# Moving four VectorE steps of a windowed top-k attention loop to ScalarE and GpSimd

## What was changed

On VectorE the loop keeps the top-k alone. LN2's mean and variance come from ScalarE: `accum_out` on the copy to X1, and on a Square of the centred row. The context is copied from PSUM by ScalarE and scaled on GpSimd by RR, the refined reciprocal of the denominator, which is one GpSimd product more. The Hebbian branch handles two pairs at once (256 columns), with its gate as Sign and Relu on ScalarE. ScalarE's order changes; TensorE's order changes only in that the norms come on even pairs.

```diff
 # GpSimd
 def refined(k):
     ...
+    need(pool, newton_step, 5 * k + 2)
+    g.tensor_tensor(RR[:], RD[:], ND[:, 1], ALU.mult).then_inc(newton_step, 1)
 def scaled(k):
-    g.tensor_tensor(CR[:], CN[:], ND[:, 1], ALU.mult).then_inc(newton_step, 1)
+    g.tensor_tensor(CR[:], CN[:], RR[:], ALU.mult).then_inc(newton_step, 1)
 def hebbian(k):
-    need(pool, gate_ready, k + 1)
-    need(pool, qh_copied, k + 1)
-    need(pool, o_ready, k)
-    g.tensor_tensor(G[:], G0[:], QH[:], ALU.mult).then_inc(heb_ready, 1)
+    need(pool, invq_ready, k // 2 + 1)
+    g.tensor_tensor(QI[:], QH[:], IQ[:], ALU.mult).then_inc(unit_heb, 1)
+    need(pool, unit_heb, k // 2 + 1)
+    need(pool, gate_ready, k // 2 + 1)
+    g.tensor_tensor(G[:], QI[:], open_gate[:], ALU.mult).then_inc(heb_ready, 1)
 def body(i, e):
-    hebbian(i)
+    if e == 0:
+        hebbian(i)
 # ScalarE
 def denominator(k):
-    need(act, den_summed, k + 1)
+    need(act, context_ready, k + 1)
+    need(act, newton_step, 5 * k - 1)
     a.activation(LD[:], pD, ACT.Ln, bias=eps[:, 1:2]).then_inc(lnden_ready, 1)
+    a.activation(CN[:], pC, ACT.Copy).then_inc(cn_ready, 1)
     ...
 def query_norm(k):
     a.activation(LQ[:], pN, ACT.Ln, bias=eps[:, 2:3]).then_inc(lnq_ready, 1)
+    a.activation(above[:], pN, ACT.Sign, bias=eps[:, 3:4]).then_inc(above_ready, 1)
     a.activation(QH[:], pH, ACT.Copy, scale=0.1).then_inc(qh_copied, 1)
+def query_gate(k):
     a.activation(IQ[:], LQ[:], ACT.Exp, scale=-0.5).then_inc(invq_ready, 1)
+    a.activation(open_gate[:], above[:], ACT.Relu).then_inc(gate_ready, 1)
+def centre(k):
+    a.activation(minus_mean[:], sum2[:], ACT.Copy, scale=-1.0 / D).then_inc(minus_mean_ready, 1)
+def spread(k):
+    a.activation(squared2[:], X1[:], ACT.Square, bias=minus_mean[:], accum_out=spread2[:]).then_inc(spread2_ready, 1)
+def ln_spread(k):
+    a.activation(lnv2[:], spread2[:], ACT.Ln, bias=eps[:, 0:1], scale=1.0 / D).then_inc(lnv2_ready, 1)
 def residual(k):
-    a.activation(X1[:], pA, ACT.Copy).then_inc(x1_copied, 1)
+    a.activation(X1[:], pA, ACT.Copy, accum_out=sum2[:]).then_inc(x1_copied, 1)
 def body(i, e):
+    centre(i - 2)
+    scores(2 * i + 1, 1)
+    spread(i - 2)
+    ln_distance(2 * i, 0)
+    ln_spread(i - 2)
+    weights_t(i - 1, 1)
     rstd(i - 2)
+    distance(2 * i, 0)
     shift(i - 2)
+    influence(2 * i, 0)
     normed(i - 2)
-    ln_distance(2 * i, 0)
-    weights_t(i - 1, 1)
-    distance(2 * i, 0)
-    scores(2 * i + 1, 1)
-    influence(2 * i, 0)
+    denominator(i - 1)
     modulate(i - 2)
-    denominator(i - 1)
-    result(i - 2)
     ...
-    query_norm(i)
     if e == 0:
+        query_norm(i)
         values(i)
+    result(i - 2)
     scores(2 * i + 2, 0)
+    if e == 0:
+        query_gate(i)
+    weights_t(i, 0)
     ln_distance(2 * i + 1, 1)
-    weights_t(i, 0)
     distance(2 * i + 1, 1)
     residual(i - 1)
     influence(2 * i + 1, 1)
 # VectorE
 def end_group(n, u):
     ...
+    group_ready(n + 1)
     dve.sem_inc(group_taken)
-def normalise(k):
-    v.tensor_tensor(CN[:], pC, RD[:], ALU.mult).then_inc(cn_ready, 1)
-def gate(k):
-    v.scalar_tensor_tensor(G0[:], pN, 0.04, IQ[:], ALU.is_gt, ALU.mult).then_inc(gate_ready, 1)
-def moments(k):
-    v.bn_stats(stats2[:], X1[:]).then_inc(stats2_found, 1)
-def moments_out(k):
-    v.bn_aggr(mv2[:], stats2[:]).then_inc(mv2_ready, 1)
 # TensorE
 def context(i):
-    need(pe, gate_ready, i + 1)
+    need(pe, den_ready, i)
 def norms(k):
-    t.matmul(pN, co("same_head"), runs(Q2, column(k, e), [1, RUN]), start=True, stop=True)
+    t.matmul(pN, co("same_head"), Q2[:, cols], start=True, stop=True)
     ...
 def body(i, e):
     normed_t(i - 2)
     context(i - 1)
     feed_forward(i - 2)
-    norms(i, e)
     if e == 0:
+        norms(i)
         values(i)
```

More of the change, by code:

```diff
@@ L119, in build @@
         bb = sb("bb", [P, 2])
-        eps = sb("eps", [P, 3])
+        eps = sb("eps", [P, 4])
         HM2 = sb("HM2", [P, B, NH])
@@ L143, in build @@
         CR = sb("CR", [P, P])
[L144 to L148, removed]
+        RR = sb("RR", [P, P])
+        LQ = sb("LQ", [P, SUPER])
+        IQ = sb("IQ", [P, SUPER])
+        QH = sb("QH", [P, SUPER])
+        above = sb("above", [P, SUPER])
+        open_gate = sb("open_gate", [P, SUPER])
+        QI = sb("QI", [P, SUPER])
+        G = sb("G", [P, SUPER])
         CG = sb("CG", [P, P])
@@ L151, in build @@
         X1 = sb("X1", [P, D])
-        stats2 = sb("stats2", [P, 6])
-        mv2 = sb("mv2", [P, 2])
+        sum2 = sb("sum2", [P, 1])
+        squared2 = sb("squared2", [P, D])
+        spread2 = sb("spread2", [P, 1])
         lnv2 = sb("lnv2", [P, 1])
@@ L166, in build @@
         pC = bank[5][:, 0:P]
-        pD = bank[6][:, 3 * P:4 * P]
-        pN = bank[6][:, 0:P]
-        pH = bank[6][:, P:2 * P]
+        pD = bank[5][:, P:2 * P]
+        pN = bank[6][:, 0:SUPER]
+        pH = bank[6][:, SUPER:2 * SUPER]
         pA = bank[7][:, 0:P]
@@ L227, in build @@
         context_ready = sem("context_ready")
-        stats2_found = sem("stats2_found")
         top8_found = sem("top8_found")
@@ L241, in build @@
         qh_copied = sem("qh_copied")
+        above_ready = sem("above_ready")
         gate_ready = sem("gate_ready")
+        unit_heb = sem("unit_heb")
         heb_ready = sem("heb_ready")
@@ L247, in build @@
         x1_copied = sem("x1_copied")
-        mv2_ready = sem("mv2_ready")
+        spread2_ready = sem("spread2_ready")
         lnv2_ready = sem("lnv2_ready")
@@ L391, in refined @@
                     g.tensor_tensor(ND[:, 0], DEN[:], RD[:], ALU.mult).then_inc(newton_step, 1)
-                    need(pool, newton_step, 4 * k + 1)
+                    need(pool, newton_step, 5 * k + 1)
                     g.tensor_tensor(ND[:, 1], two[:, 0:1].to_broadcast([P, P]), ND[:, 0],
                                     ALU.subtract).then_inc(newton_step, 1)
+                    need(pool, newton_step, 5 * k + 2)
+                    g.tensor_tensor(RR[:], RD[:], ND[:, 1], ALU.mult).then_inc(newton_step, 1)
             def scaled(k):
                 if known(k, PAIRS):
-                    need(pool, newton_step, 4 * k + 2)
+                    need(pool, newton_step, 5 * k + 3)
                     need(pool, cn_ready, k + 1)
-                    g.tensor_tensor(CR[:], CN[:], ND[:, 1], ALU.mult).then_inc(newton_step, 1)
+                    g.tensor_tensor(CR[:], CN[:], RR[:], ALU.mult).then_inc(newton_step, 1)
             def gated(k, e):
                 if known(k, PAIRS):
[L406 to L409, removed]
+                    need(pool, newton_step, 5 * k + 4)
+                    need(pool, heb_ready, (k - e) // 2 + 1)
+                    by_run = G[:].rearrange("p (r e t) -> p r e t", e=2, t=RUN)
+                    g.tensor_tensor(CG[:].rearrange("p (r t) -> p r t", r=RUNS), CR[:].rearrange("p (r t) -> p r t", r=RUNS),
+                                    by_run[:, :, e, :], ALU.add).then_inc(newton_step, 1)
+                    need(pool, newton_step, 5 * k + 5)
                     need(pool, att_ready, k)
@@ L574, in query_norm @@
                 if known(k, PAIRS):
-                    need(act, norms_ready, k + 1)
+                    need(act, norms_ready, k // 2 + 1)
+                    need(act, heb_ready, k // 2)
                     a.activation(LQ[:], pN, ACT.Ln, bias=eps[:, 2:3]).then_inc(lnq_ready, 1)
+                    a.activation(above[:], pN, ACT.Sign, bias=eps[:, 3:4]).then_inc(above_ready, 1)
                     a.activation(QH[:], pH, ACT.Copy, scale=0.1).then_inc(qh_copied, 1)
-                    need(act, lnq_ready, k + 1)
+            def query_gate(k):
+                if known(k, PAIRS):
+                    need(act, lnq_ready, k // 2 + 1)
                     a.activation(IQ[:], LQ[:], ACT.Exp, scale=-0.5).then_inc(invq_ready, 1)
+                    need(act, above_ready, k // 2 + 1)
+                    a.activation(open_gate[:], above[:], ACT.Relu).then_inc(gate_ready, 1)
+            def centre(k):
+                if known(k, PAIRS):
+                    need(act, x1_copied, k + 1)
+                    a.activation(minus_mean[:], sum2[:], ACT.Copy, scale=-1.0 / D).then_inc(minus_mean_ready, 1)
+            def spread(k):
+                if known(k, PAIRS):
+                    need(act, minus_mean_ready, k + 1)
+                    a.activation(squared2[:], X1[:], ACT.Square, bias=minus_mean[:],
+                                 accum_out=spread2[:]).then_inc(spread2_ready, 1)
+            def ln_spread(k):
+                if known(k, PAIRS):
+                    need(act, spread2_ready, k + 1)
+                    a.activation(lnv2[:], spread2[:], ACT.Ln, bias=eps[:, 0:1], scale=1.0 / D).then_inc(lnv2_ready, 1)
             def rstd(k):
                 if known(k, PAIRS):
-                    need(act, mv2_ready, k + 1)
-                    a.activation(lnv2[:], mv2[:, 1:2], ACT.Ln, bias=eps[:, 0:1]).then_inc(lnv2_ready, 1)
```

(50 more changed lines are left out.)

## The computation

```
h = layernorm(x) * (1 + ca) + sa                        # x: 2 x 2048 x 128
q = relu(h @ enc_q);  v = relu(h @ enc_v)               # 8 heads of 16
for each head, each position, over its last 64 positions:
    dist = sqrt(sum((k - q)^2 * metric) + 1e-8)
    topd, idx = the 32 smallest distances
    infl = exp(-topd);  infl = infl / (sum(infl) + 1e-8)
    context = sum(infl * v[idx])
    gate = |q| > 0.2
    context = context + gate * 0.1 * (q / max(|q|, 1e-12)) @ (U @ V)     # the Hebbian branch
    o = q * context
x = x + ga * (o @ decoder)
x = x + gb * (real(ifft(fft(layernorm(x) * (1 + cb) + sb) @ w)) + bias)  # LN2, then the feed-forward
```

## Baseline

| | |
|---|---|
| time, median of 3 runs | 437.59 us (437.56 to 440.94) |
| profiled execution: time, span | 440.42 us, 438.6 us |
| DVE busy in the span | 396.3 us (90%) |
| PE, ACT, POOL busy | 319.3, 278.6, 248.4 us |
| DVE from 192 to 288 us | 91.21 of 96 us busy, 805 instructions (a pair has 100) |
| shares of the chain of waits that ended last | issue 37%, POOL 27%, PE 12%, DVE 8%, ACT 8% |
| DVE in the loop, mean of one: L828, L833, L816, L823 | 294, 165, 288, 281 ns |
| ACT in the loop, mean of one: L530 Ln, L536 Exp, L542 Exp | 508, 417, 425 ns |
| ACT in the loop, mean of one: L593 shift, L599 normed | 295, 493 ns |
| one GpSimd product of 128 x 128 (L391) | 456 ns |

### One profiled run, no edit

One profiled execution on the slowest core, in us unless ns is written; L12 is line 12 of the kernel. 1 busy time (PEld: TensorE's weight loads), 2 busy tenths in 40 slices (PEclk: granted clock), 3 DMA queues, 4 the chain that ended last, 5 costly groups with the idle time before them and its releaser, 6 DMA issues.

```text
span 438.6 us, 19531 instructions
## 1 busy us (share of the span) xinstructions
PE 319.3 (73%) x6138; PEld 219.8 (50%) x6138; DVE 396.3 (90%) x3340; ACT 278.6 (64%) x857; POOL 248.4 (57%) x405
## 2 busy tenths in 40 slices
PE   3847858787777777786868777778768687877744
PEld 3524536454545545464646454555546454545533
DVE  4998899999999999999999999999999999999960
ACT  2674556676666666666666667666667676666652
POOL 2245456656555666656656555666556656555542
PEclk9988699989898989899898989898999989898976
DMA  8210101101011111111110101111111101011000
GB/s 265 66 43 34 46 32 55 38 22 43 29 45 36 51 36 51 36 51 36 51 36 6 51 30 51 36 51 36 51 36 51 36 30 42 21 45 37 8 7 13
DMA packets 20947, 19.07 MB, mean 43 GB/s; under 512 B 1984, under 2 KB 20544, under 8 KB 20928
## 3 DMA queue, kind: packets, MB, share of 16 engines
q1 hardware_dynamic: 20352, 17.31, 11.7%
q10 hardware_dynamic: 576, 1.52, 1.0%
HBM read 3.62 MB, written 2.10 MB: 13 GB/s over the span
## 4 chain that ended last, share of the span: by engine, by line
issue 37%; POOL 27%; PE 12%; DVE 8%; ACT 8%; POOLq 4%; DMA 2%; SPq 0%; DVEq 0%; ACTq 0%
POOL A L365 7%; POOL Y L373 5%; POOL W L385 5%; PE bank L990 4%; PE bank L1030 3%; POOL O L411 3%; POOL ND L391 3%; POOL CG L408 3%; ACT Y L536 3%; DVE R L799 2%; DMA X<-x 2%; POOLq L265 2%; ACT Y L542 1%; POOLq L411 1%; POOLq L365 1%
## 5 line engine op out<-in xcount | busy, mean ns | idle before, releaser
L799 DVE MATCH_REPLACE8 R<-top,R 128x67 f32<-128x67 f32 x768 | 154.6, 214 | 0.0
L794 DVE MAX8 top<-R 128x8 f32<-128x67 f32 x768 | 117.1, 215 | 0.0
L365 POOL TENSOR_TENSOR A<-Q,HM 128x512 f32 (+1 forms) x64 | 68.5, 1071 | 3.6 <-DVE HM L697 3.6
L385 POOL TENSOR_TENSOR W<-Y,R 128x268 f32<-128x268 f32 x64 | 48.4, 756 | 37.8 <-ACT Y L542 33.8
L391 POOL TENSOR_TENSOR ND<-DEN,RD 128x128 f32<-128x128 f32 x32 | 14.6, 456 | 93.2 <-ACT DEN L570 93.2
L560 ACT ACTIVATE WT<-bank 128x512 f32<-128x512 f32 x64 | 37.8, 591 | 46.3 <-PE bank L990 46.2
L945 PE MATMUL bank<-KN,CO 128*32 128x268 f32 x512 | 49.5, 463 | 22.1 <-POOL A L365 17.2
L799 DVE MATCH_VALUE_LOAD R<-top,R 128x8 f32 x768 | 61.0, 79 | 0.0
L990 PE MATMUL bank<-CO,W 128*128 128x128 f32 x256 | 46.9, 314 | 9.3 <-POOL W L385 9.2
L799 DVE MATCH_REPLACE8 R<-first,S 128x67 f32<-128x67 f32 x256 | 51.5, 214 | 0.0
L951 PE MATMUL bank<-KQ,A 128*32 128x67 f32 x2048 | 50.7, 250 | 0.0
(11 more groups left out here) (123 smaller groups left out, 704.7 us busy)
## 6 DMA issues: line engine op xcount, KB each, us to landing
KQ<-Q SPq DMA_DIRECT2D x32, 160.0 KB, 2.1
KN<-QM SPq DMA_DIRECT2D x32, 160.0 KB, 2.1
HV<-HT SPq DMA_DIRECT2D x16, 160.0 KB, 2.1
X<-x SPq DMA_DIRECT2D x8, 256.0 KB, 7.8
out<-OUT SPq DMA_DIRECT2D x32, 64.0 KB, 1.5
CO<-consts ACTq DMA_DIRECT2D x1, 537.5 KB, 6.8
WE<-weights ACTq DMA_DIRECT2D x1, 449.0 KB, 4.6
WE<-weights ACTq DMA_DIRECT2D x1, 433.5 KB, 7.7
```

Of the source, the lines that this page charges most:

```text
L365: g.tensor_tensor(A[:, u].rearrange("p s k (h t) -> p (s k) h t", t=ROWS), q, m.to_broadcast([P, RUNS, NH, ROWS]), ALU.mult).then_inc(expa ...
L385: g.tensor_tensor(frame, Y[:, u], R[:, u], ALU.mult).then_inc(weights_ready, 1)
L794: v.max(found[:, k], src[:, u, k]).then_inc(top8_found, 1)
L799: v.match_replace(R[:, u, k], found[:, k], src[:, u, k], TAKEN).then_inc(marked, 1)
```

## A guess before measuring

The prediction took a ring across the in-order engines, about 11.9 us a pair, as the bound, not VectorE; its terms summed to some 3 us a pair, about 90 us on some 30 pairs: 526 us, 495 to 552 in 8 of 10 cases.

## Measured

The kernel now needs 36.8% more time.

The changed kernel took 601.06 us (median of 4 runs, 597.59 to 603.64) against 439.26 us before (median of 4; the table of before has the first three). The ratio is 1.368, 95% interval 1.357 to 1.379: slower by 162 us, or 5.1 us for each of the 32 pairs.

What follows compares the result with a forecast made beforehand.

Steps and rivals of the forecast that it cites:

- VectorE is hardly in the ring: Loop: the cycle across in-order engines, W to the next group pair's W, lasts about 11.9 us, with VectorE hardly in it.
- The context waits for XN2: +1.7 us a pair: WT to context: TensorE transposes XN2 first, now made after WT; about 2.3 us replace 0.63 us, +1.7 a pair.
- Ln behind WT: +0.5 us a pair: ScalarE, transposes to W: Ln of group 2i + 1 now stands behind WT, which waits for O; +0.5 us a pair.
- RR +0.5, CN and the whole context +0.35: Context to next W: one more GpSimd product +0.5 us; denominator waiting for whole context and sharing ScalarE with copy CN +0.35.
- The LN2 chain ahead of WT shortens: -0.2: W to WT on ScalarE: less LN2 work ahead of WT saves 0.2 us a pair, an estimate.
- The sum is some 3 us a pair, on some 30 pairs about 90 us: Whole loop: all lengthening and shortening terms together add some 3 us a pair, about 90 us over some 30 pairs.
- +0.85: Context to next W: +0.5 us for the extra GpSimd product and +0.35 for the denominator's wait and the copy CN.
- +0.3: Even pairs: norms of 256 columns, values and gate ahead of the next transposes and WT; about +0.3 us mean, an estimate.

## Review

### Why the prediction had the direction right and the size too small

The forecast was a slowdown to 526 us, and 601 us were measured. The main cause of the slowdown is ScalarE's new order. The loop does not run at VectorE's pace but at that of a ring through the in-order engines: the weights W on GpSimd, their transposes on TensorE, the copy WT on ScalarE, the context, the denominator, the next W, the product O, attention and transposes again, then Exp twice and W. The new order put ScalarE's LN2 result behind WT, while TensorE still transposes that result ahead of the context. With ScalarE's old order and all moved work kept, the kernel took 497.4 us instead of 601.1.

- "VectorE is hardly in the ring." Right: with four operations and a wait taken from it, VectorE stood still for 179 of 596 us, waiting for scores, where it had been 90% busy. The Trainium skill's page "Perfetto Trace Analysis", under "Identifying the Most-Contended Engine", takes the engine with the highest occupancy as the one to optimize first. This case's trace goes the other way: before, VectorE's share of the chain that ended last was 8%.
- "The context waits for XN2: +1.7 us a pair." Right as a step: from WT to the context took 0.64 us before and 2.34 us after. Putting the context ahead of that transpose on TensorE, and nothing else, brought 601.1 to 523.6 us. Moving only the last three LN2 steps behind WT in the kernel of before brought 439.4 to 494.7 us. That the size came out to the digit is luck: at the higher clock the step was +1.5.
- "Ln behind WT: +0.5 us a pair." Right: swapping the two back brought 601.1 to 583.9 us, 0.54 us a pair. The step from the transposes to W grew by 0.82, and by 0.62 where the clock was held up.
- "RR +0.5, CN and the whole context +0.35." Right in sum where the clock was high, by traces and not by a run of their own: from the context to the next W took 0.8 us more than before, and at the lower clock of the changed kernel 1.53 more. With the old order and the clock held up, 470.3 us are left against 438.2, the price of the moved work, GpSimd's new order and the useless matmuls together.
- "The LN2 chain ahead of WT shortens: -0.2." Wrong in sign as a mean, +0.14. In even pairs W to WT did shorten (2.02 us, before 2.59); in odd pairs it took 3.22 (before 2.37). There the copy of the scores, now at the head of ScalarE's body, waited 2.06 us for scores that TensorE could not yet make, since GpSimd had put two Hebbian products of 256 columns, and a wait of 2.35 us for their input from ScalarE, ahead of the expansion that feeds them. Ln and WT stood behind that copy. This is read from the trace; GpSimd's order was not undone. With ScalarE's old order and TensorE's gaps filled, W to WT took 2.19 us, 0.28 less than before: the chain did shorten, and the new order hid it.
- "The sum is some 3 us a pair, on some 30 pairs about 90 us." This is the step that failed: it was 5.1 us a pair. The sum had no term for TensorE's clock: every TensorE piece of the ring was priced at its duration before, when the granted clock was 0.93 in the loop. The longer ring left TensorE 62 to 64 us of work in 96 instead of 73, and the granted clock was 0.73 and then 0.63. The context's parts took 1.08 us each instead of 0.65 and 0.77, so that the +0.85 from the context to the next W became +1.53. The norms of 256 columns, values and scores ahead of the attention swelled too, so that their +0.3 became +0.94. With useless matmuls in TensorE's gaps, and the rest as changed, the clock was 0.98 in the loop and the kernel took 542.3 us, 103 over before: the pair was 2.9 us over before, close to the sum, the step from the context to W +0.80, and the term of +0.3 nothing at all.

The parts overlap, since a shorter ring also raises the clock. Undone in this order, the loss falls into 104 us for ScalarE's order (with the clock that came back with it, 0.69 to 0.79 over the span), 27 for the clock that was still lost, and 32 for the moved work, against before in the same series (438.2 us). Starting with the clock instead, it alone gives 59, the old order on top of it 72 (542.3 to 470.3), and the same 32 stay. ScalarE's order is the largest part either way.

The Trainium skill's page "TensorE: Matmul & The Clock Gate", under "What's actually happening", says that the lower clock is the default and that activity releases it. The runs agree: adding work to TensorE raised the granted clock from 0.69 to 0.93 over the span and made the kernel faster.

### What to carry to other kernels

In a pipeline of in-order engines, follow one buffer from its making in one pass to its making in the next and add up the steps: if that ring is as long as the pass, relieving an engine outside it cannot make the pass shorter, and what an operation delays in the ring the pass pays: here 1.5 to 1.7 us for one transpose that waited for its input. When a change moves operations, check the order of the consumer too: here one line on TensorE, left where it was, cost 77 us. When the ring passes through TensorE, price its part at the lower clock as well if the change makes TensorE wait longer.

### What the runs showed of the hardware

Filling the gaps of a waiting TensorE with matmuls that nothing reads took 59 us off 601 us, and 27 us off 497 us. ScalarE's `accum_out` puts a second instruction behind the activation, about 0.19 us each time, which starts before the activation ends, as in these rows of the changed kernel:

```profile
290.20 0.39 ACT L611 ACTIVATE squared<-X,minus_mean 128x128 f32<-128x128 f32 x1
290.49 0.19 ACT L611 ACTIVATION_READ_ACCUMULATOR squared<-X,minus_mean 128x1 f32 x1
```
